# Counting the scores over a threshold with ScalarE's signs, beside VectorE's count of the equal ones

**Profile.** How to read it: one execution, slowest core, us unless ns; L and a number is a source line. 1 busy time by engine, 2 the same in 40 slices (tenths; PEclk the granted TensorE clock), 3 DMA queues, 4 the chain that set the end, 5 groups by cost and what they waited for, 6 DMA issues and landing times.

```text
span 927.8 us, 15239 instructions
## 1 busy us (share of the span) xinstructions
PE 747.0 (81%) x3342; PEld 365.5 (39%) x3342; DVE 809.8 (87%) x1322; ACT 592.1 (64%) x1106; POOL 651.6 (70%) x659
## 2 busy tenths in 40 slices
PE   2778888789999999999999900001599999999998
PEld 1335454444444444444444400001245444454543
DVE  4798888769999999999999997997788888888874
ACT  2558788769999999999999900000345454455543
POOL 1246566749999999999999900000388888888986
PEclk9989999869999999999999955555799999999999
DMA  7210000005445444544544406600278898989840
GB/s 258 80 57 1 0 0 0 0 24 205 203 203 204 203 203 203 203 203 203 204 202 202 202 27 173 279 1 0 90 255 289 279 308 272 282 285 301 268 145 23
DMA packets 61664, 151.77 MB, mean 164 GB/s; under 512 B 6406, under 2 KB 27974, under 8 KB 61126
## 3 DMA queue, kind: packets, MB, share of 16 engines
q1 hardware_dynamic: 51062, 143.11, 42.9%
q10 hardware_dynamic: 10576, 8.38, 2.8%
HBM read 76.23 MB, written 71.30 MB: 159 GB/s over the span
## 4 chain that ended last, share of the span: by engine, by line
DVE 54%; PE 29%; POOL 8%; issue 4%; DMA 2%; ACT 1%; POOLq 1%; ACTq 0%; DVEq 0%; SPq 0%
DVE sort_a L688 9%; DVE high_banks L693 8%; DVE high_banks L691 8%; DVE sort_a L689 8%; PE low_banks L1284 6%; PE high_banks L1256 6%; PE high_banks L1261 4%; PE high_banks L1263 4%; PE high_banks L1262 4%; DVE sort_c L599 2%; POOL s_scan L438 2%; POOL h_lo L451 2%; DVE high_banks L699 1%; DVE high_banks L701 1%; DVE sort_a L696 1%
## 5 line engine op out<-in xcount | busy, mean ns | idle before, releaser
L307 POOL TENSOR_TENSOR sort_b<-sort_a,sort_b 128x512 f16<-128x512 f32 x192 | 226.9, 1211 | 160.6 <-ACT sort_b L1051 158.5
L463 POOL TENSOR_TENSOR h_ring<-h_ring,s_scan 128x512 f32<-128x512 f32 x256 | 325.7, 1279 | 15.0 <-ACT h_ring L1023 8.9
L1051 ACT ACTIVATE sort_b<-sort_a 128x512 f16<-128x512 f32 x192 | 113.9, 624 | 134.8 <-DVE sort_a L893 119.3
L1023 ACT ACTIVATE h_ring<-low_banks,par 128x512 f32<-128x512 f32 x256 | 175.8, 687 | 1.2 <-PE low_banks L1186 0.6
L1017 ACT ACTIVATE s_scan<-low_banks,par 128x512 f32<-128x512 f32 x256 | 175.8, 687 | 1.0
L1284 PE MATMUL low_banks<-sort_c,sel 128*128 (+1 forms) x256 | 97.8, 385 | 11.8 <-DVE sort_a L893 6.1
L1184 PE MATMUL low_banks<-h_hi,up_hi 128*128 (+1 forms) x256 | 97.5, 381 | 0.7 <-ACT scores L999 0.7
L1185 PE MATMUL low_banks<-h_lo,up_hi 128*128 (+1 forms) x256 | 97.5, 381 | 0.0
L1186 PE MATMUL low_banks<-h_hi,up_lo 128*128 (+1 forms) x256 | 97.5, 381 | 0.0
L1184 PE MATMUL low_banks<-h_hi,gate_hi 128*128 (+1 forms) x256 | 97.5, 381 | 0.0
L1185 PE MATMUL low_banks<-h_lo,gate_hi 128*128 (+1 forms) x256 | 97.5, 381 | 0.0
(11 more groups left out here) (240 smaller groups left out, 1365.7 us busy)
## 6 DMA issues: line engine op xcount, KB each, us to landing
gated_up<-h_ring SPq DMA_DIRECT2D x128, 512.0 KB, 2.6
h_ring<-gated_up SPq DMA_DIRECT2D x32, 512.0 KB, 4.3
h_hi<-gated_up SPq DMA_DIRECT2D x32, 512.0 KB, 4.6
h_lo<-gated_up SPq DMA_DIRECT2D x32, 512.0 KB, 4.8
xres<-in_x SPq DMA_DIRECT2D x32, 128.0 KB, 2.2
up_hi<-gated_up SPq DMA_DIRECT2D x8, 512.0 KB, 4.4
up_lo<-gated_up SPq DMA_DIRECT2D x8, 512.0 KB, 5.5
gate_hi<-gated_up SPq DMA_DIRECT2D x8, 512.0 KB, 5.7
```

Of the source, the lines that this page charges most:

```text
L307: ops.tensor_tensor(act_lo[:, k % RING, :], act[:, k % RING, :], act_hi[:, k % RING, :], ALU.subtract).then_inc(done, 1)
L463: nc.gpsimd.tensor_tensor(h, h, silu_up[:, k % 4, :], ALU.mult).then_inc(gated_up, 1)
L1023: A(h_ring[:, q % SLOTS, (k % GROUP) * PT:(k % GROUP + 1) * PT], bank[2 + k % 2][:], ACT.Identity, bias=bgate_c[:, k:k + 1], scale=1.0 / W ...
```

**Old kernel.**

| what | value |
|---|---|
| median of three runs | 931.43 us |
| profiled execution, its own time | 929.66 us |
| profiled execution, span | 927.8 us |
| VectorE busy | 809.8 us (87%) |
| TensorE busy | 747.0 us (81%) |
| GpSimd busy | 651.6 us (70%) |
| ScalarE busy | 592.1 us (64%) |
| VectorE's share of the chain that ended last | 54% |
| TensorE's share of that chain | 29% |

**Reference program.**

```python
def _grouped_routing_scores(router_scores):     # T = 8192 tokens, 64 experts
    T, En = router_scores.shape
    Tq = T // G                                 # G = 64
    budget = Tq * K                             # K = 16
    order = jnp.argsort(-router_scores, axis=0)
    sorted_vals = jnp.take_along_axis(router_scores, order, axis=0)
    group_score = sorted_vals.reshape(Tq, G, En).sum(axis=1)
    _, top_flat = jax.lax.top_k(group_score.reshape(-1), budget)
    gmask = jnp.zeros((Tq * En,), bool).at[top_flat].set(True).reshape(Tq, En)
    mask_sorted = jnp.broadcast_to(gmask[:, None, :], (Tq, G, En)).reshape(T, En)
    mask = jnp.zeros((T, En), bool).at[order, jnp.arange(En)[None, :]].set(mask_sorted)
    fs = jnp.where(mask, router_scores, 0.0)
    return fs / (fs.sum(axis=-1, keepdims=True) + 1e-06)

fs = _grouped_routing_scores(router_scores)
up = jnp.einsum('td,edh->teh', xt, Wup) + bup
gate = jnp.einsum('td,edh->teh', xt, Wgate) + bgate
h = jax.nn.silu(up) * gate * fs[:, :, None]
out = jnp.einsum('teh,ehd->td', h, Wdown) + fs @ bdown
```

**Patch.** ScalarE forms the sign of (score - threshold) for every score and sums the signs, beside VectorE's pass that counts the equal scores. With n scores in a partition, the sum of signs is above - below, and n = above + equal + below, so above = (n + signs - equal) / 2. TensorE adds the signs and the negated count of the equal ones in one accumulation over the two halves, and VectorE multiplies by 0.5 and adds `HALF`, which is 4096. A one-column sign operation stands ahead of ScalarE's wait.

```diff
+        tick_s = sb("tick_s", [P, 1])
...
             dve.wait_ge(row_done, 2)
+            V.tensor_scalar(rc[:, 11:12], bank[5][:, P:P + 1], -1.0, None, ALU.mult).then_inc(thr_ready, 1)
             route.then_wait(V.tensor_copy(rc[:, 10:11], bank[5][:, P:P + 1]))
             thr = rc[:, 10:11]
 
-            route.add(V.tensor_scalar(work[:], scores[:], thr, None, ALU.is_gt, ALU.add, accum_out=rc[:, 16:17]))
-            route.add(V.tensor_scalar(src[:], scores[:], thr, None, ALU.is_equal, ALU.add, accum_out=rc[:, 17:18]))
-            dve.wait_ge(route_step, route.n)
-            V.tensor_copy(rc[:, 18:20], rc[:, 16:18]).then_inc(rsum_ready, 1)
+            route.then_wait(V.tensor_scalar(src[:], scores[:], thr, None, ALU.is_equal, ALU.add, accum_out=rc[:, 17:18]))
+            V.tensor_scalar(rc[:, 18:19], rc[:, 17:18], -1.0, None, ALU.mult).then_inc(rsum_ready, 1)
             dve.wait_ge(rsum_done, 2)
 
-            route.then_wait(V.tensor_copy(rc[:, 20:22], bank[4][:, 2:4]))
+            route.add(V.tensor_copy(rc[:, 21:22], bank[4][:, 3:4]))
+            route.then_wait(V.tensor_scalar(rc[:, 20:21], bank[4][:, 2:3], 0.5, float(HALF), ALU.mult, ALU.add))
...
+            A(tick_s[:], one_c, ACT.Sign)
+            s.wait_ge(thr_ready, 1)
+            A(sort_b[:], scores[:], ACT.Sign, bias=rc[:, 11:12], accum_out=rc[:, 16:17]).then_inc(rsum_ready, 1)
...
-            pe.wait_ge(rsum_ready, 2)
-            M(bank[4][:, 2:3], const("pair_sum"), rc[:, 18:19], start=True, stop=True)
-            M(bank[4][:, 3:4], const("shift_up"), rc[:, 19:20], start=True, stop=True).then_inc(rsum_done, 1)
+            pe.wait_ge(rsum_ready, 3)
+            M(bank[4][:, 2:3], const("pair_sum"), rc[:, 16:17], start=True, stop=False)
+            M(bank[4][:, 2:3], const("pair_sum"), rc[:, 18:19], start=False, stop=True)
+            M(bank[4][:, 3:4], const("shift_up"), rc[:, 17:18], start=True, stop=True).then_inc(rsum_done, 1)
```

More of the change, by code:

```diff
@@ L202, in adaln_kernel @@
         swap_in = [sem(f"swap_in{k}") for k in range(2)]
-        tie_ready, tie_done, rsum_ready, rsum_done, least_ready, row_ready, row_done, fs_ready = (
+        tie_ready, tie_done, rsum_ready, rsum_done, least_ready, row_ready, row_done, thr_ready, fs_ready = (
             sem(n) for n in ("tie_ready", "tie_done", "rsum_ready", "rsum_done", "least_ready", "row_ready", "row_done",
-                             "fs_ready"))
+                             "thr_ready", "fs_ready"))
         choose_step, rden_ready = sem("choose_step"), sem("rden_ready")
@@ L727, in _ @@
             blocks = src[:].rearrange("p (q g) -> p q g", g=G)
-            work = dst
             route = Chain(dve, route_step)
```

**Outcome.** About level: a run takes 0.35% less time than it did.

The kernel after takes 927.4 us against 931.39 us (medians of 11 executions each); the ratio is 0.9965, with a 95% interval of 0.9952 to 0.9978. That is 3.3 us less, and the interval is 2.0 to 4.5 us.

The account below looks back on a forecast made before the run. VectorE alone was taken to bound the kernel where the change acts. The terms -4.40 + 0.19 + 0.44 + 0.07 = -3.7 us took 931.4 us to 927.7 us, between 925.5 and 930.3.

Parts of the forecast that it names:

- A pass is worth 4.40 us on the chain: Before the last stage: moving VectorE's first pass over the scores to ScalarE takes 4.40 us off the chain.
- ScalarE's pass is the shorter: Beside VectorE's pass: ScalarE's 4096 columns take 3.6 us plus 0.2 us for the sum, ending some 0.7 us ahead.
- the negation: Ahead of the pass on the chain: negating the threshold adds a gap of 0.19 us.
- a third product: On TensorE, joining the counts: a third product of one column adds 0.44 us to the chain.
- one more small operation: On VectorE after the products: one more small operation adds about 0.07 us, since such operations overlap in part.
- What is saved reaches the end: Last stage: TensorE is soon busy 14.31 of 20 us, nothing waits for a fixed time, so the 3.7 us gain remains.
- A small sign operation ahead: On ScalarE ahead of its wait: lets the sign's table be loaded in idle time; no size given.
- The strongest way to a slower kernel: Last stage: TensorE's clock stays 0.50 for another 20 us, costing 8.6 us, giving 936.3 us; chance of slower 0.03.
- A gain of 0.4%: Whole kernel: 927.7 us from 931.4 us; chances 0.28 faster by over 0.5%, 0.69 within 0.5%, 0.03 slower.

**Why the prediction was right.**

The main cause: one of VectorE's two passes over the 128x4096 scores left the chain of waits, because ScalarE now makes the other count at the same time. With the overlap alone undone (ScalarE's pass held back until VectorE's count was done, every instruction kept) the time went back to that of the kernel before, ratio 1.0005 (0.9990 to 1.0019), while the change as it is gave 0.9965 (0.9952 to 0.9978). In the traces, the stretch from the threshold to the last stage's first product was 15.97 us before, 12.11 us with the change and 16.00 us with the overlap undone. Point by point:

- *A pass is worth 4.40 us on the chain.* This held. With the count of those above left out and nothing in its place, the stretch from the threshold to the last stage's first product shrank from 15.97 to 11.57 us, by 4.40 us.
- *ScalarE's pass is the shorter, 3.6 us and 0.2 us for reading the sum.* This held: it took 3.71 and 0.19 us, the first 0.1 us more than forecast, and ended 0.75 us ahead of VectorE's pass; 0.7 us was forecast. By the Trainium skill, "ScalarE: Activation LUTs", section "What ACT_TABLE_LOAD costs", an activation with a per-partition bias takes about 280 ns and 0.833 ns a column; an estimate from that for 4096 columns is 3.69 us, and the trace's 3.71 us agrees.
- *The change adds 0.19 us for the negation, 0.44 us for a third product and 0.07 us for one more small operation, 0.70 us in all.* It adds 0.54 us (12.11 against 11.57 us with nothing in the pass's place). The third product costs 0.42 us: VectorE's wait for the products grew from 1.11 to 1.53 us. (The rows of the kernel before gave 0.43 and not 0.44 us: the products end at 650.85 and 651.28 us.) The small operation costs the 0.07 us that were forecast, a figure that the two products' rows do not show but other rows of that trace do, where two small operations start at 652.94 and 653.01 us. The negation was mis-sized: it was charged 0.19 us, as if the next operation waited for its end, but the copy of the threshold starts 0.08 us behind it, and the pass starts 0.26 us after the first of them instead of 0.19 us, so it costs 0.07 us. So the local gain was 3.86 us and not 3.7.
- *What is saved reaches the end.* This held, but not for the reason given. The reason was that TensorE is soon busy for 14.31 of 20 us, so nothing waits there for something at a fixed time; the same row has VectorE busy for 17.46 of the 20 us, and how busy TensorE is does not show that nothing waits for a fixed time. Moving the start of the stage shows it. The last stage, from its first product to VectorE's last group, lasted 267.3 to 267.5 us in five of six profiles, with starts between 652.07 and 665.52 us; with two further counts of 4.5 us each on the chain it began 9.03 us later after the threshold and was no longer. The first profile of the changed kernel had 268.05 us, because TensorE's one-column sums of the weights were held up once at 688 us, for a cause that stays open; a second one had 267.32 us.
- *A small sign operation ahead lets the table of the sign be loaded in idle time.* This step missed, at no cost: no load was made. The kernels before and after have the same three loads of 1283 ns, none for the sign, and the small sign operation took 193 ns, so it had no load to bring forward. By the Trainium skill, "ScalarE: Activation LUTs", section "Table sets: the hidden batching unit", cheap functions such as relu, copy, identity and abs are in every set of tables. That the sign is one of them too is a guess; what the trace shows is that it ran behind the silu and the identity without a load.
- *The strongest way to a slower kernel, a clock that stays low for another 20 us and costs 8.6 us.* It did not come: the mean clock was 1.00 from 660 to 680 us. It did rise later after the first product than in the kernel before, 9 to 10 us behind it in one profile, and the last stage was no longer for it (267.32 us). Its price was not put to the test, since no run had the low clock for 20 us of the stage; the part that the runs had cost nothing. With the count of those above left out, the mean clock of the stage's first 20 us was 0.71 against 0.92 before, TensorE was busy for 16.36 instead of 13.85 us of them, VectorE for 16.76 us in both, and the last stage took 267.51 against 267.50 us.
- *A gain of 0.4%, just under the half per cent.* The two measurements gave ratios of 0.9965 and 0.9962, that is 3.3 and 3.5 us; the 3.86 us of the trace, 0.41%, lies in both intervals. That the forecast of 927.7 us lies only 0.3 us from the measured 927.4 us is partly luck: the median of the kernel before was 931.39 us in one set of executions and 929.27 us in another, that of the kernel after 927.4 and 925.8 us. The time alone could not have said whether 3.3 or 3.9 us is right, since the moment at which the threshold is ready differs by 4.0 us from one execution to another (640.37 to 644.38 us), a difference that is there within the first 100 us, far ahead of the change.

**What to carry to other kernels.**

In a stretch where one engine works and the others wait, ask for each of its long passes whether an idle engine can make it at the same time: the chain then keeps only the longer of the two passes, and what joins the two results is added to it. Here 4.40 us came off and 0.54 us was added, most of it (0.42 us) one more TensorE product in the join. Where the effect is smaller than the spread of executions, measure the stretch between two events of the trace and the length of what follows it, rather than the whole time.

**What the runs showed that was not expected.**

TensorE's clock, at 0.50 (1.2 GHz) while it waited for VectorE, did not rise to 1.00 (2.4 GHz) at a fixed time after the last stage's first product. In the kernel before, the rise fell into the first 5 us (mean clock 0.66); in the kernel after, it came later. Busy times by window, the columns being PE, PEld, DVE, ACT, POOL, then clock and transfers, for the kernel before:

```profile
656.90:661.90 5.00, 3.41 (x12) 1.16 (x13) 3.82 (x6) 1.58 (x3) 1.89 (x2) 0.66 0.29 100
661.90:671.90 10.00, 6.43 (x28) 2.68 (x28) 7.94 (x12) 3.37 (x8) 5.17 (x5) 1.00 0.48 160
```

and for the kernel after, from its own first product:

```profile
652.48:657.48 5.00, 3.41 (x12) 1.08 (x13) 3.81 (x6) 1.58 (x3) 1.89 (x2) 0.50 0.27 93
657.48:667.48 10.00, 7.59 (x29) 3.62 (x28) 7.95 (x12) 3.37 (x8) 5.17 (x5) 0.88 0.50 163
```

TensorE was busy 7.59 instead of 6.43 us in the second window, at a mean clock of 0.88 instead of 1.00, and VectorE did the same work in the same time (7.95 and 7.94 us). In the first 15 us of the stage VectorE is the busier one (11.76 us against 9.85 us for TensorE in the kernel before), and the late rise cost nothing. In the second profile of the kernel after it rose later still, 9 to 10 us after the first product at 656.15 us, and the last stage was as short as in the others (267.32 us). Busy times by window of that profile:

```profile
664.00:665.00 1.00, 1.00 (x4) 0.32 (x3) 0.97 (x5) 0.63 (x2) 0.00 (x0) 0.50 0.00 0
665.00:666.00 1.00, 1.00 (x5) 0.39 (x4) 1.00 (x1) 0.52 (x1) 0.92 (x1) 0.65 0.54 102
666.00:667.00 1.00, 1.00 (x6) 0.62 (x5) 0.13 (x1) 0.84 (x2) 1.00 (x2) 1.00 0.93 373
```

With the count of those above left out, the clock even fell back to 0.50 between 667 and 671 us, behind a pause of 2.05 us in TensorE's work; the kernel before has the same pause, 2.67 us long, and its clock stayed at 1.00. The same 5 us, from 15 to 20 us after the first product, in the kernel before and in that one:

```profile
671.90:676.90 5.00, 4.01 (x20) 1.56 (x19) 5.00 (x6) 1.83 (x4) 4.09 (x3) 1.00 0.59 210
667.07:672.07 5.00, 5.00 (x18) 2.07 (x17) 5.00 (x6) 1.84 (x4) 4.08 (x3) 0.67 0.60 210
```

TensorE needed all of the 5 us instead of 4.01, VectorE was busy throughout in both, and the last stage was as long as before (267.51 and 267.50 us). In all six profiles VectorE is busy for 16.76 us of the stage's first 20, at mean clocks from 0.71 to 0.92.

Also, VectorE and ScalarE read the same 128x4096 scores at the same time and VectorE's pass stayed at 4.48 us.
